# A third buffer for the rounded down weights of the experts, another order of the routing steps, and paired norms in attention

**Profile.** The page is one execution under the profiler, slowest core; times in us unless marked ns, Lnnn a source line. Parts: engine busy times, 40 slices in busy tenths (PEclk is TensorE's granted clock), DMA queues, the critical chain, the costliest instruction groups (busy, mean ns, idle before and its releaser), DMA issues. The chain is left out here.

```text
span 2084.6 us, 30208 instructions
## 1 busy us (share of the span) xinstructions
PE 1738.5 (83%) x11138; PEld 1418.3 (68%) x11138; DVE 1471.6 (71%) x3097; ACT 1229.6 (59%) x2447; POOL 919.4 (44%) x872
## 2 busy tenths in 40 slices
PE   4888758988887276898779999789999998997899
PEld 2678636866786144686659787567777776776688
DVE  6677667758776566677578666778678777776665
ACT  3266545653665038714851443888878878878443
POOL 0267553002674710210451210267778777787411
PEclk8999968999999578888889998999999999999799
DMA  7367521512775310000001010000000000000110
GB/s 265 91 216 244 176 78 39 171 38 71 225 238 165 105 33 1 1 1 0 1 25 66 25 38 1 21 8 24 22 22 21 29 17 20 26 13 1 50 38 33
DMA packets 74320, 138.63 MB, mean 67 GB/s; under 512 B 11444, under 2 KB 52532, under 8 KB 73140
## 3 DMA queue, kind: packets, MB, share of 16 engines
q1 hardware_dynamic: 63412, 107.23, 15.7%
q0 software_dynamic: 10752, 29.37, 4.7%
HBM read 112.45 MB, written 24.12 MB: 66 GB/s over the span
## 5 line engine op out<-in xcount | busy, mean ns | idle before, releaser
L79 PE MATMUL ps<-work_r 128*128 128x256 f32 (+2 forms) x1392 | 293.1, 303 | 50.7 <-POOL ering_r L91 23.9
L79 PE MATMUL ps<-H_r,wt_r 128*128 128x512 f32 (+1 forms) x732 | 290.5, 437 | 10.9 <-DVE wt_r L91 7.9
L79 PEld LDWEIGHTS ps<-work_r 128*128 128x128 f32 (+1 forms) x1392 | 220.9, 187 | 68.9 <-ACT work_r L87 29.6
L79 PE MATMUL ps<-wt,work 128*128 128x256 f32 (+2 forms) x1144 | 242.0, 386 | 18.4 <-ACT work L87 8.7
L87 ACT ACTIVATE work<-ps 128x512 f32<-128x512 f32 (+3 forms) x355 | 167.7, 495 | 143.2 <-PE ps L79 120.5
L91 DVE TENSOR_TENSOR work<-work,ps 128x512 f32<-128x512 f32 (+4 forms) x314 | 177.6, 566 | 95.9 <-ACT work L87 60.8
L79 PEld LDWEIGHTS ps<-wt,work 128*128 128x128 f32 (+1 forms) x1144 | 182.2, 210 | 46.8 <-ACT work L87 11.5
L145 POOL DMA_INDIRECT work<-Hd,work x128 | 143.5, 1121 | 151.0 <-DVE ering L95 66.4
L99 DVE SCALAR_TENSOR_TENSOR wt<-ps,wt 128x511 f32<-128x511 f32 (+2 forms) x234 | 174.5, 748 | 36.1 <-ACT wt L87 30.5
L79 PE MATMUL ps<-ering_r,work_r 128*128 128x256 f32 (+1 forms) x806 | 193.0, 306 | 1.0 <-ACT work L87 1.0
L91 POOL TENSOR_TENSOR work<-work 128x256 f32<-128x256 f32 (+2 forms) x164 | 139.7, 853 | 117.3 <-ACT work L87 88.2
(11 more groups left out here) (224 smaller groups left out, 4149.7 us busy)
## 6 DMA issues: line engine op xcount, KB each, us to landing
ering<-in_moe_w SPq DMA_DIRECT2D x85, 624.0 KB, 4.2
ye<-work SPq DMA_DIRECT2D x64, 256.0 KB, 2.4
wt<-in_ssd_wg SPq DMA_DIRECT2D x64, 128.0 KB, 2.2
ye<-early SPq DMA_DIRECT2D x1, 4096.0 KB, 14.6
wt<-in_ssd_wg SPq DMA_DIRECT2D x8, 512.0 KB, 3.6
Hd<-H SPq DMA_DIRECT2D x16, 128.0 KB, 1.7
wt<-in_ret_fc SPq DMA_DIRECT2D x2, 1024.0 KB, 11.5
work<-Hd,work POOLq DMA_INDIRECT x128, 3.8
```

The lines of the kernel that those rows point to most:

```text
L79: self.last = self.e.matmul(o, l, r, start=start, stop=stop, skip_group_check=True)
```

**Old kernel.**

| | before |
|---|---|
| time, median of 3 runs | 2083.09 us (2078.40 to 2088.72) |
| time of the profiled execution | 2086.45 us |
| span in the trace | 2084.6 us |
| mean granted TensorE clock | 0.913 |
| TensorE matmul busy | 1738.5 us (83%) |
| VectorE busy | 1471.6 us (71%) |
| ScalarE busy | 1229.6 us (59%) |
| GpSimd busy | 919.4 us (44%) |
| ScalarE table loads | 115, 147.5 us |

**Task.**

```python
def _moe_block(x2d, wg_router, w_gate, w_up, w_down, ws_gate, ws_up, ws_down):   # T=1024, D=256, E=32, F=176
    scores = jax.nn.softmax(x2d @ wg_router.T, axis=-1)
    topk_w, topk_idx = jax.lax.top_k(scores, TOP_K)                              # TOP_K = 6
    topk_w = topk_w / (jnp.sum(topk_w, axis=-1, keepdims=True) + 1e-20)
    flat_idx = topk_idx.reshape(-1)
    oh = jax.nn.one_hot(flat_idx, E, dtype=jnp.int32)
    pos = jnp.cumsum(oh, axis=0) - 1
    pos_in_e = jnp.take_along_axis(pos, flat_idx[:, None], axis=1)[:, 0]
    C = CAP_FACTOR * (T * TOP_K // E)                                            # 384 rows an expert
    valid = pos_in_e < C
...
    xe = jnp.zeros((E, C, D), x2d.dtype).at[flat_idx, safe_pos].add(x_rep)
    g = jnp.einsum('ecd,edf->ecf', xe, w_gate)
    u = jnp.einsum('ecd,edf->ecf', xe, w_up)
    ye = jnp.einsum('ecf,efd->ecd', jax.nn.silu(g) * u, w_down)
    y_tok = ye[flat_idx, safe_pos] * vmask
    y = jnp.sum(y_tok.reshape(T, TOP_K, D) * topk_w[..., None], axis=1)
    sh = jax.nn.silu(x2d @ ws_gate) * (x2d @ ws_up) @ ws_down
    return y + sh
...
    x = x + 0.5 * _L0_ffn_ref(_layernorm(x, axis=-1), ...)        # stage 0: moe0
    x = x + _L0_attn_ref(_layernorm(x, axis=-1), ...)
    x = x + 0.5 * _L0_ffn_ref(_layernorm(x, axis=-1), ...)        # stage 2: moe0 again
    x = x + 0.5 * _L1_ffn_ref(_layernorm(x, axis=-1), ...)
    x = x + _L1_attn_ref(_layernorm(x, axis=-1), ...)             # stage 4: attn
...
```

**Change tried.** In the mixture, the rounded down weights get a third buffer (it lies over a scratch that the one-hot tables use earlier in the stage). ScalarE writes them, and GpSimd subtracts them, in the step `in(e)` where both did so in `mid(e)`, which stands one turn of the pipeline later. In the first stage the routing steps are put in another order between the shared products, and `table` comes behind `down 32`; in the third stage `table` and `slots` move back by some steps. Some VectorE operations of routing segment 9 go to segment 8. In attention an even tile waits one turn of the loop longer before its norm, so that the norms of two tiles stand side by side.

```diff
@@ moe0_order
             if si == 0:
                 todo.append(("up", 32, 0))
-                for t in range(HALF, NT):
-                    todo += [("nb", 0, t), ("turn", 0, t)]
+                todo += [("nb", 0, t) for t in range(HALF, NT)]
+                for seg in range(2, 8):
+                    todo.append(("half", si, 0, seg))
+                todo.append(("swiglu", 32, 0))
+                todo += [("turn", 0, t) for t in range(HALF, NT)]
                 todo.append(("half", si, 1, 0))
-                for seg in range(2, 9):
-                    todo.append(("half", si, 0, seg))
+                todo.append(("half", si, 0, 8))
                 todo.append(("half", si, 1, 1))
+                todo.append(("onehot", si, 0))
+                todo.append(("up", 32, 1))
+                for seg in range(2, 8):
+                    todo.append(("half", si, 1, seg))
+                todo.append(("swiglu", 32, 1))
+                todo.append(("half", si, 1, 8))
+                todo.append(("onehot", si, 1))
+                todo.append(("up", 33, 0))
+                for h in (1, 0):
+                    for seg in (9, 10):
+                        todo.append(("half", si, h, seg))
+                todo.append(("down", 32))
+                todo.append(("table", si))
             else:
...
-            todo.append(("table", si))
-            todo.append(("up", 33, 0))
-            for h in range(2 if si == 0 else 1):
...
+                todo.append(("up", 33, 0))
+                todo.append(("table", si))
                 for seg in (9, 10):
-                    todo.append(("half", si, 1 - h, seg))
-            todo.append(("slots", si))
+                    todo.append(("half", si, 1, seg))
+                todo.append(("down", 32))
+            todo.append(("swiglu", 33, 0))
+            todo.append(("up", 33, 1) if si == 0 else ("slots", si))
             weigh_steps(todo, si, 0, 17, 20)
-            todo.append(("down", 32))
-            todo.append(("swiglu", 33, 0))
-            todo.append(("up", 33, 1))
+            todo.append(("slots", si) if si == 0 else ("up", 33, 1))
             weigh_steps(todo, si, 0, 20, 24)
@@ attn_order
                     todo.append((step, t))
                     yield
+                if t % 2 == 0:
+                    yield
                 yield from after(todo, si, t, begun)
 
             for t in range(NT + 8):
-                for age in (2, 0, 1, 3, 4, 5, 6, 7, 8, 9):
+                for age in (2, 0, 1, 3, 4, 5, 6, 7, 8, 9, 10):
@@ v_half: code, most and keep go from segment 9 to segment 8
+                v.tt(r.code, pos, bc(ecap[:, 0:32].unsqueeze(1), [128, n, 32]), ALU.add).then_inc(V)
...
+                v.ts(r.keep, pos, float(CAP), ALU.is_lt).then_inc(V).frees(b)
             elif seg == 9:
...
@@ the buffers, ScalarE's and GpSimd's part
-        M0.wgr, M0.wdr = [W(GU) for _ in range(2)], [W(WP - GU) for _ in range(2)]
+        M0.wgr, M0.wdr = [W(GU) for _ in range(2)], [W(WP - GU) for _ in range(2)] + [spare[:, 0:WP - GU]]
@@ a_weights
             a.wait_ge(esem[slot_of(e)], si, e)
-            if e >= 2:
-                a.wait_ge(PE, "up" if part == "gu" else "out", si, e - 2)
+            if part == "gu" and e >= 2:
+                a.wait_ge(PE, "up", si, e - 2)
+            if part == "dn":
+                a.wait_ge(PE, "table", si)
+                if e >= 3:
+                    a.wait_ge(PE, "out", si, e - 3)
             a.act(rnd(h), ering[:, slot_of(e), cut], ACT.Copy).then_inc(A, part, si, e)
@@ a_moe0, step "in"
                     a.then_inc(A, "xh", si, e)
+                    if e >= 2:
+                        a_weights(a, si, e, "dn")
@@ a_moe0, step "mid"
                     a.act(rnd(hi[:, 0, :]), lo[:, 0, :], ACT.Copy).then_inc(A, "ah", 0, si, e)
-                    if e >= 2:
-                        a_weights(a, si, e, "dn")
@@ g_moe0
-                elif s[0] == "in" and s[1] + 3 < 32:
-                    g_rows(g, si, s[1] + 3)
-                elif s[0] == "mid" and s[1] >= 2:
-                    low_weights(g, si, s[1], "dn")
+                elif s[0] == "in":
+                    if s[1] + 3 < 32:
+                        g_rows(g, si, s[1] + 3)
+                    if s[1] >= 2:
+                        low_weights(g, si, s[1], "dn")
```

More of the change, by code:

```diff
@@ L831, in v_half @@
                 v.stt(r.cw, r.sel, -512.0, r.cw, ALU.mult, ALU.add).then_inc(V, "place", si, h)
-            elif seg == 9:
-                b = ps.of("count", si, h)
-                pos = b.ap[:, 0:n * 32].rearrange("p (t e) -> p t e", e=32)
                 v.tt(r.code, pos, bc(ecap[:, 0:32].unsqueeze(1), [128, n, 32]), ALU.add).then_inc(V)
-                v.wait_ge(V)
-                v.tt(r.code, r.code, drop, ALU.subtract).then_inc(V)
                 if h:
@@ L841, in v_half @@
                     v.red(most, b.ap[:, 256:288], ALU.max).then_inc(V)
-                    v.wait_ge(V)
+                v.ts(r.keep, pos, float(CAP), ALU.is_lt).then_inc(V).frees(b)
+            elif seg == 9:
+                v.wait_ge(V)
+                v.tt(r.code, r.code, drop, ALU.subtract).then_inc(V)
+                if h:
                     v.ts(most, most, float(MAIN), ALU.is_gt).then_inc(V)
@@ L845, in v_half @@
                     v.copy(over, most).then_inc(V, "over", si)
-                v.wait_ge(V)
-                v.ts(r.keep, pos, float(CAP), ALU.is_lt).then_inc(V).frees(b)
                 v.wait_ge(V)
@@ L1066, in a_weights @@
         def a_weights(a, si, e, part):
-            h, cut = (M0.wgr[e % 2], slice(0, GU)) if part == "gu" else (M0.wdr[e % 2], slice(GU, WP))
+            h, cut = (M0.wgr[e % 2], slice(0, GU)) if part == "gu" else (M0.wdr[e % 3], slice(GU, WP))
             a.wait_ge(esem[slot_of(e)], si, e)
-            if e >= 2:
-                a.wait_ge(PE, "up" if part == "gu" else "out", si, e - 2)
+            if part == "gu" and e >= 2:
[4 more added lines that the diff above has]
+                    a.wait_ge(PE, "out", si, e - 3)
             a.act(rnd(h), ering[:, slot_of(e), cut], ACT.Copy).then_inc(A, part, si, e)
         def low_weights(q, si, e, part):
-            h, cut = (M0.wgr[e % 2], slice(0, GU)) if part == "gu" else (M0.wdr[e % 2], slice(GU, WP))
+            h, cut = (M0.wgr[e % 2], slice(0, GU)) if part == "gu" else (M0.wdr[e % 3], slice(GU, WP))
             w = ering[:, slot_of(e), cut]
@@ L1128, in pe_moe0 @@
                     pe.wait_ge(splitter(e, "dn"), "dn", si, e)
-                    w = (M0.wdr[e % 2], ering[:, slot_of(e), GU:WP])
+                    w = (M0.wdr[e % 3], ering[:, slot_of(e), GU:WP])
                     for j in range(NJ):
```

**Forecast.** TensorE was taken as the busiest engine in the expert loops but not full, idling partly for GpSimd's remainder. Gains of 16 (mixtures) + 3 (routing) + 3 (attention) = 22 us gave 2083 - 22 = 2061 us, between 2040 and 2080.

**Effect.** The edit cost 0.92% of the run time.

| | before | after |
|---|---|---|
| time, median | 2083.19 us (2078.40 to 2089.28, 10 runs) | 2102.09 us (2096.69 to 2111.02, 10 runs) |
| ratio after/before | | 1.0092, 95% interval 1.0073 to 1.0111 |
| span of the profiled execution | 2084.6 us | 2098.0 us |
| mean granted TensorE clock | 0.913 | 0.912 |
| TensorE / VectorE / ScalarE / GpSimd busy | 1738.5 / 1471.6 / 1229.6 / 919.4 us | 1741.0 / 1471.4 / 1228.0 / 900.0 us |

The kernel became slower by 0.9% (19 us), where 22 us less were forecast. No engine has more work. What changed is the time in which the same work is done.

What follows compares the result with a forecast made beforehand.

Steps and rivals of the forecast that it cites:

- TensorE's wait for the remainder vanishes, 11 us in each mixture: Expert loops: TensorE's wait for GpSimd's remainder of the down weights vanishes; 22 us at most, 16 us counted for both mixtures.
- a faster loop also presses on the DMA queues: Expert loops: a faster loop loads the DMA queues more, 0.74 busy already; a reason for counting 16 us, not 22.
- the rounding ahead of the silu delays ScalarE's chain, 2100 us: Expert loops: silu, product, rounding, remainder bound the loop, 0.3 us more on 60 turns; slower by over 0.5% had chance 0.07.
- The routing step, 3 us: Routing, stretch 40 to 80 us: the new order fills some of 7.4 us without matmuls with shared products; 3 us gained.
- The attention step, 3 us: Attention: pairing removes two or three of six table loads (7.7 us), square roots wait 16.2 us; 3 us gained.

Runs made afterwards that it cites:

- the orders alone: The changed kernel with the down weights' part undone (two buffers, rounding and subtraction in mid(e)), new routing order and paired norms kept: 2069.16 us, ratio 0.9935.
- the weights' part alone: The kernel before with only the down weights' third buffer and rounding and subtraction in in(e), routing and attention as before: 2114.18 us, ratio 1.0163.

**Why the prediction was wrong.**

Forecast were 22 us less, 2061 us, between 2040 and 2080. Measured were 2102.09 us, 18.9 us more.

**The main cause: the loads of weights land later, and the loop over the experts hangs on them.** SyncE issues the load of expert e+4 behind the output of expert e, and ScalarE comes to that output, or to the rounding that it needs, only after it has rounded the landed weights of expert e+2. So two experts take 5.3 us of engine work (5.25 us before the change) plus one landing. The load landed in 4.2 us before the change and in 5.9 us after it; 9.5 and 11.2 us for two experts, and the two loops over 32 experts went from 165.3 and 166.9 us to 182.4 and 183.7 us. ScalarE's wait for weights went from 5.2 to 21.0 us in a stretch of 80 us. That this round trip is what limits the loop is shown by one edit: with the load issued ahead of the wait for the output and its store, the changed kernel took 2031.8 us instead of 2102.1, its loops 147.7 and 146.1 us, although each load then took 6.8 us.

**What made the landing longer: the gathers of token rows.** In the old order GpSimd held its gathers until it had subtracted the late rounded part of the down weights, and so issued them mostly 0.5 and 1.8 to 2.5 us behind each load. With the early rounding it issues them 2.0 and 0.7 us ahead of the first load of a pair and mostly 1.3 and 0.1 us ahead of the second, and the gathers' rows move beside the first part of the load. With the gathers made to wait for the output whose copying also releases the load, and all else of the change kept, they were issued mostly 0.2 us ahead of a load and 1.1 to 1.8 us behind it, the loads landed in 4.3 us and the kernel took 2074.1 us. With no gathers from expert 8 on the loads landed in 4.2 us and the first loop took 163.1 us. From 1.5 to 3.0 us behind a load's issue the load moved 416 KB and the gathers nothing before, and 101 KB and 89 KB after; in the 2.6 us from 1.5 us on, all DMA engines together moved 318 GB/s before and 222 GB/s after. The place of the gathers is not the only thing that lengthens a landing: in the kernel before with its loads issued ahead of the wait for the output, the gathers stayed behind the loads, and these landed in 5.3 us though evenly spaced. The Trainium skill, "DMA: Bandwidth & Descriptors", section "Issuing engines are not separate DMA queues", says that DMAs from the scalar, sync and gpsimd engines run on the same 16 DMA engines and interleave; by that rule a gather delays a load although other engines issued them, and these traces agree (4.2 against 5.9 us).

**The step that failed: "TensorE's wait for the remainder vanishes, 11 us in each mixture", from which 16 us less were counted for both.** The wait did vanish, and yet the two loops became 33.9 us longer. The wait was taken for what held the loop, and the round trip of the loads held it at the same time: 5.3 + 4.2 = 9.5 us for two experts, 4.75 us for one. Taking a wait off a loop that another cycle holds at the same length gives almost nothing: where the landing stayed at 4.2 us, because most gathers were left out, the first loop with the early rounding took 163.1 us against 164.8 us with the late one and all gathers. The trace before named that cycle in a row that the prediction did not use, ScalarE waiting for a load, 7.6 us in 15 times; short waits, but at about every second expert of the first loop. The sum of a wait was read as its worth, and the longer landing that the change brought was not in the sum at anything near its size.

**The step "a faster loop also presses on the DMA queues".** It was named from the DMA share of 0.74 and counted with some 6 us together with the longer ScalarE queue. The place was right, the mechanism and the size were not: the loop did not become faster, and the longer landing cost some 17 us in each loop. It came not from more bytes in the same time (the rate fell from 235 to 204 GB/s between 120 and 240 us) but from which transfers share the engines.

**The way that was named for "slower": the rounding ahead of the silu delays ScalarE's chain, 2100 us.** The number is close, the reason is not the one. In the changed kernel with the load issued ahead of the store the rounding still stands ahead of the silu, and it is the fastest of all. Rounding early is in fact good once the loads come early: the loops then took 147.7 and 146.1 us, and 158.8 and 159.3 us with the late rounding (2031.8 and 2070.0 us in all, of which the new routing order is a part).

**The routing step, 3 us.** It was sized too small. The first loop started at 73.9 us instead of 90.7, so 16.8 us were gained ahead of it, and 3.1 us lost between the loops. Only the idle 7.4 us between 40 and 80 us were read; the first 40 us, with TensorE busy for 16.9 us (24.1 after), and the stretch behind 80 us were not.

**The attention step, 3 us.** The stretch that holds attention went from 225.7 to 225.2 us, with two table loads of 1.28 us less, so 0.5 us of the 3 us came (1.0 us with the orders alone). The square roots' wait of 16.2 us, named with this step, was for VectorE and not for the table loads: 10.5 us for the row statistics (`lmv`) and 5.8 us for `lrs`. In the trace after it was 15.3 us, all for `lmv`.

**How it adds up.** With the weights' part alone the kernel took 2114.2 us (+30.3), with the orders alone 2069.2 us (-14.7), each against 2083.9 us. The sum is +15.6 us, both together +18.9 us. The 95% intervals of the two parts are wide enough for the gap of 3 us.

**What stays open.** Why the loads fall into pairs: a single delayed load did not keep them apart, and they pair without gathers too. Pairs alone cost little: without gathers, and with the loads 3.3 to 3.8 us apart, the median landing was 4.2 us and the second load of a pair took 4.0 to 5.4 us. Open as well is why evenly spaced loads, 4.4 to 4.8 us apart with the gathers behind them, landed in 5.3 us. The stretch behind attention, with the same code, was 6.2 us shorter in the trace after (1178.9 instead of 1185.1 us); the traces of the other variants that compute the whole lie between 1178.8 and 1185.1 us, with no clear relation to the variant, and it isn't explained.

**What to carry to other kernels.**

Before a wait is counted as gain, look for the cycle that would hold the loop without it: add up the landing and the work until the next issue that hangs on it, and divide by the number of loop turns that this issue lies ahead (two experts here). If that equals the period, the wait is worth next to nothing until the transfer is issued earlier; here one load moved ahead of one wait brought 70 us in the changed kernel and 14 us in the one before. An engine that is made to run ahead also issues its DMAs earlier, so list every transfer that it starts and see which others it will now run beside.

**What the runs showed of the hardware that was not expected.**

- Where gathers of 128 KB are issued relative to a load of 624 KB went with a landing 40% longer: 4.2 us with the two gathers 0.5 and some 2.3 us behind it, 5.9 us with them 2.0 and 0.7 or 1.3 and 0.1 us ahead, 4.2 us without them. The bytes are the same in the first two. It isn't the whole of it: with the gathers behind and loads every 4.4 to 4.8 us the landing was 5.3 us.
- The packets of a gather follow late: a gather took 3.9 us from issue to landing for 128 KB, where a plain store of 256 KB took 2.5 us. Two gathers issued 0.6 and 1.8 us behind a load moved their rows from 3.0 to 4.5 us behind its issue, when the load was nearly done; from 1.0 to 3.0 us not one KB of theirs moved.
- More bandwidth and a longer landing go together without harm when the load is early: 6.8 us a load, at 236 and 238 GB/s, gave the shortest loops, 147.7 and 146.1 us.
- The granted clock was 1.00, the level of 2.4 GHz, over the first loop of the fastest kernel, and 0.93 over that of the changed kernel, where TensorE waited for operands from VectorE (27.2 us from 100 to 330 us). The same 32 experts kept it busy for 134 us and for 144 us.
